# A coupled-oscillator and GRU recurrence: three-term sums in PSUM, the linear parts on GpSimd, and six GRU pairs between low and high products

**Profiler page.** One profiled execution on the slowest core, in us unless ns is written; L12 is line 12 of the kernel. 1 busy time (PEld: TensorE's weight loads), 2 busy tenths in 40 slices (PEclk: granted clock), 3 DMA queues, 4 the chain that ended last, 5 costly groups with the idle time before them and its releaser, 6 DMA issues. The chain is left out here.

```text
span 6814.7 us, 334114 instructions
## 1 busy us (share of the span) xinstructions
PE 5756.0 (84%) x135392; PEld 4526.4 (66%) x135392; DVE 4841.4 (71%) x28956; ACT 2955.3 (43%) x14239; POOL 1930.4 (28%) x6505
## 2 busy tenths in 40 slices
PE   4888888888888888888888888577777799999599
PEld 3888888888888888888888888322223455555244
DVE  6877888787877878788888787355553677777733
ACT  2444444444444444444444444243431455555311
POOL 2333333333333333333333333100001333333300
PEclk9999999999999999999999999888887899999799
DMA  2000000000000000000000000000000344444200
GB/s 107 5 5 5 5 5 5 5 5 5 5 5 5 5 5 5 5 5 5 5 5 5 5 5 5 12 11 17 19 19 38 72 85 84 77 85 72 73 6 18
DMA packets 330111, 156.06 MB, mean 23 GB/s; under 512 B 281280, under 2 KB 318144, under 8 KB 327360
## 3 DMA queue, kind: packets, MB, share of 16 engines
q1 hardware_dynamic: 328512, 133.42, 8.7%
HBM read 49.47 MB, written 4.19 MB: 8 GB/s over the span
## 5 line engine op out<-in xcount | busy, mean ns | idle before, releaser
L220 ACT ACTIVATE tanh_parts<-state 128x8 f16<-128x8 f32 x4096 | 850.3, 209 | 1628.8 <-DVE state L435 1357.5
L130 PE MATMUL osc0a<-tanh_parts,coupling_lo 128*128 128x4 f16 x8192 | 554.8, 168 | 461.8 <-ACT tanh_parts L220 252.6
L156 PE MATMUL gates<-h_parts,w_hh_lo 128*128 128x8 f16 x24576 | 814.9, 168 | 50.7 <-DVE h_parts L314 36.9
L156 PE MATMUL gates<-h_parts,w_hh_hi 128*128 128x8 f16 x24576 | 811.3, 168 | 20.9 <-issue 14.8
L156 PEld LDWEIGHTS gates<-h_parts,w_hh_lo 128*128 128x128 f16 x24576 | 737.2, 104 | 90.6 <-DVE h_parts L314 38.3
L130 PEld LDWEIGHTS osc0a<-tanh_parts,coupling_lo 128*128 128x128 f16 x8192 | 471.8, 105 | 486.6 <-issue 276.2
L156 PEld LDWEIGHTS gates<-h_parts,w_hh_hi 128*128 128x128 f16 x24576 | 739.9, 104 | 28.1 <-issue 28.0
L130 PE MATMUL osc1a<-tanh_parts,coupling_lo 128*128 128x4 f16 x8192 | 560.1, 167 | 57.6 <-issue 27.3
L130 PE MATMUL osc1b<-tanh_parts,coupling_lo 128*128 128x4 f16 x8192 | 551.5, 166 | 30.0 <-issue 29.5
L130 PE MATMUL osc0b<-tanh_parts,coupling_lo 128*128 128x4 f16 x8192 | 548.9, 166 | 0.0
L362 DVE SCALAR_TENSOR_TENSOR p_rate<-state 128x16 f32<-128x16 f32 x2048 | 358.2, 175 | 248.4 <-issue 180.2
(11 more groups left out here) (270 smaller groups left out, 15535.5 us busy)
## 6 DMA issues: line engine op xcount, KB each, us to landing
l_w_head<-in_qkv_w SPq DMA_DIRECT2D x48, 256.0 KB, 3.4
l_stage<-in_w SPq DMA_DIRECT2D x8, 1024.0 KB, 5.2
l_q_stack<-l_more_prob SPq DMA_DIRECT2D x192, 32.0 KB, 1.9
l_k_stack<-l_more_prob SPq DMA_DIRECT2D x192, 32.0 KB, 1.8
l_ada_w<-in_ada_w SPq DMA_DIRECT2D x1, 6144.0 KB, 17.4
x_time_major<-in_x SPq DMA_DIRECT2D x1, 4096.0 KB, 12.5
l_w_head<-in_out_w SPq DMA_DIRECT2D x16, 256.0 KB, 4.6
l_probT<-l_prob_parts SPq DMA_TRANSPOSE x256, 3.1
```

The lines of the kernel that those rows point to most:

```text
L130: r = nc.tensor.matmul(PL[s % 2][h][:, col:col + cols], w[:, k, m * P:(m + 1) * P], TX[s % 2][:, k, 0:cols], start=first[h], stop=last, sk ...
L156: r = nc.tensor.matmul(PG[:, m * 8:m * 8 + 8], WH[w][:, k, m * P:(m + 1) * P], HX[:, k, :], start=(n == 0), stop=(n == len(gru_list) - 1), ...
L220: nc.scalar.activation(TX[s % 2][:, a:b, 0:B], kcols(q, a, b).rearrange("p (k b) -> p k b", b=B), ACT.Tanh).then_inc(c["hi_ready"], 1)
```

**Starting point.**

- median of 3 runs: 6787.22 us (6786.25 to 6787.25)
- the profiled execution's own time: 6816.72 us
- its span: 6814.7 us
- TensorE matmul busy: 5756.0 us (84%), 135392 matmuls
- VectorE busy: 4841.4 us (71%), 28956 instructions
- ScalarE busy: 2955.3 us (43%)
- GpSimd busy: 1930.4 us (28%), 6505 instructions
- from 1000 to 4000 us: granted TensorE clock: 1.00 of full speed
- from 2000 to 3000 us: TensorE, VectorE, ScalarE, GpSimd busy: 867, 792, 475, 344 us

**Reference program.**

```python
def _derivative(q, p, drive, coupling, bias):
    i_couple = jnp.tanh(q) @ coupling.T
    dq = q - q ** 3 / 3.0 - p + drive + i_couple + bias
    dp = EPSILON * (q + ALPHA - BETA * p)
    return (dq, dp)

def _rk4_step(q, p, drive, coupling, bias):
    dq1, dp1 = _derivative(q, p, drive, coupling, bias)
    dq2, dp2 = _derivative(q + 0.5 * DT * dq1, p + 0.5 * DT * dp1, drive, coupling, bias)
    dq3, dp3 = _derivative(q + 0.5 * DT * dq2, p + 0.5 * DT * dp2, drive, coupling, bias)
    dq4, dp4 = _derivative(q + DT * dq3, p + DT * dp3, drive, coupling, bias)
    q_next = q + DT / 6.0 * (dq1 + 2 * dq2 + 2 * dq3 + dq4)
    p_next = p + DT / 6.0 * (dp1 + 2 * dp2 + 2 * dp3 + dp4)
    return (jnp.clip(q_next, -CLAMP, CLAMP), jnp.clip(p_next, -CLAMP, CLAMP))
...
def cell(h, x):                       # the GRU, on x after the first layer
    gi = x @ W_ih + b_ih
    gh = h @ W_hh + b_hh
    i_r, i_z, i_n = jnp.split(gi, 3, axis=-1)
    h_r, h_z, h_n = jnp.split(gh, 3, axis=-1)
    r = jax.nn.sigmoid(i_r + h_r)
    z = jax.nn.sigmoid(i_z + h_z)
    n = jnp.tanh(i_n + r * h_n)
    h_new = (1.0 - z) * n + z * h
...
x = x + _L0_cond_ref(cond_2048, cond_2048, x, L0_cond_coupling, L0_cond_bias)
x = x + _L1_cond_ref(cond_2048, x, L1_cond_W_ih, L1_cond_W_hh, L1_cond_b_ih, L1_cond_b_hh)
```

**Modification.** The oscillator's state is held multiplied by 256 over the stage's step size. One stage's sum then has three terms of equal weight, which stand side by side in PSUM: the high product, the low product, and a term `PRE` that VectorE writes there. One `tensor_reduce` for each half adds them, where two chained operations did. The linear terms of all four stages and of the new `p` are gathered in a tile `LIN` of 5 x 16 columns, by GpSimd, with a product by constant coefficients and a sum for every part that comes in. After the last stage the tanh reads the sum as it is, and the clipped state is written by one operation behind it. The oscillator's PSUM is no longer doubled. Of the GRU's matmuls, six each are issued between the low and the high products of stages 1 and 2, and 30, 27 and 27 behind the products of stages 0, 1 and 2. The input product is spread over all eight time steps, with 18 matmuls in each. Parts of the diff with no bearing on the steady state are left out.

```diff
+SUM = [WSCALE / h for h in STEP]
...
+def linear_parts():
+    unit = [tuple(float(i == j) for j in range(5)) for i in range(5)]
+    p1, q = unit[0], unit[1:]
+    b = EPS_P * STEP[0]
+    p2 = combine((1 - b * BETA, p1), (b, q[0]))
+    p3 = combine((1, p1), (b, q[1]), (-b * BETA, p2))
+    p4 = combine((1, p1), (2 * b, q[2]), (-2 * b * BETA, p3))
+    d = EPS_P * STEP[3]
+    rest = [combine((-WSCALE, p1)),
+            combine((SUM[1], q[0]), (-WSCALE, p2)),
+            combine((SUM[2], q[0]), (-WSCALE, p3)),
+            combine((-SUM[3] / 3, q[0]), (SUM[3] / 3, q[1]), (2 * SUM[3] / 3, q[2]), (-WSCALE, p4)),
+            combine((WSCALE, p1), *((WSCALE * d * m, q[i]) for i, m in enumerate((1, 2, 2, 1))),
+                    *((-WSCALE * d * BETA * m, v) for v, m in ((p1, 1), (p2, 2), (p3, 2), (p4, 1))))]
+    held = (WSCALE, SUM[3], SUM[0], SUM[1], SUM[2])
+    return [[r[i] / held[i] for r in rest] for i in range(5)]
...
+    LIN = [sb(f"linear{z}", [P, 5, S]) for z in range(2)]
+    PART = sb("linear_part", [P, 5, S])
+    COEF = [sb(f"coef{i}", [P, 5, S]) for i in range(4)]
+    PS, PNEW = sb("p_state", [P, S]), sb("p_new", [P, S])
...
+    OSC = ps("osc", [P, 3 * 512])
...
+    OUT = [OSC[:, 0:512].rearrange("p (t x) -> p t x", t=2), OSC[:, 1024:1536].rearrange("p (t x) -> p t x", t=2)]
+    PRE = OSC[:, 512:1024].rearrange("p (h x) -> p h x", h=2)[:, :, 0:HC]
+    TERMS = [OSC[:, 768 * h:768 * (h + 1)].rearrange("p (t x) -> p x t", t=3)[:, 0:HC, :] for h in range(2)]
...
+    GRU_BETWEEN, GRU_AFTER = (0, 6, 6, 0), (30, 27, 27, 0)
+    GI_STEP = len(gi_list) // CH
...
+    def pe_low(z, s):
+        c, prev = sets[z], sets[1 - z]
+        def mm(m, k, start):
+            h, col = m // HB, m % HB * B
+            nc.tensor.matmul(OUT[h][:, 0, col:col + B], C[1][:, k, m * P:(m + 1) * P], TX[s % 2][:, k, 0:B],
+                             start=start, stop=False, skip_group_check=True)
+        nc.tensor.wait_ge(c["hi_ready"], 2 * s + 1)
+        for h in range(2):
+            if h == 1:
+                nc.tensor.wait_ge(*((c["q_ready"], 2 * s) if s else (prev["q_ready"], 8)))
+            for k in range(*half[0]):
+                for m in range(*half[h]):
+                    mm(m, k, k == 0 and m == half[h][0])
+        nc.tensor.wait_ge(c["hi_ready"], 2 * s + 2)
+        for k in range(*half[1]):
+            for m in range(K):
+                mm(m, k, False)
...
+    def pe_high(z, s):
         c = sets[z]
...
         nc.tensor.wait_ge(c["lo_ready"], s + 1)
-        for a, b in half:
-            for m in range(a, b):
+        for h in range(2):
+            for m in range(*half[h]):
                 for k in range(K):
-                    r = mm(m, k, C[0], 2 * B, last=(k == K - 1 and m == b - 1))
+                    col = m % HB * B
+                    r = nc.tensor.matmul(OUT[h][:, :, col:col + B], C[0][:, k, m * P:(m + 1) * P],
+                                         TX[s % 2][:, k, :].rearrange("p (t b) -> p t b", t=2), start=False,
+                                         stop=(m == half[h][1] - 1 and k == K - 1), skip_group_check=True)
             r.then_inc(c["mm_done"], 1)
...
+        for m, w, x, k in gi_list[i * GI_STEP:(i + 1) * GI_STEP]:
+            r = nc.tensor.matmul(PI[m // 4][:, (m % 4) * CH * B:(m % 4 + 1) * CH * B],
+                                 WI[w][:, k, m * P:(m + 1) * P], XH[x][:, k, ds((chunk - 1) * CH * B, CH * B)],
+                                 start=(w == x == k == 0), stop=(w == 1 and k == K - 1))
+        if i == CH - 1:
...
+            done = 0
             for s in range(4):
-                pe_osc(z, s)
-                if s < 3 and gru:
-                    pe_gru(z, 32 * s, 32 * s + 32)
+                pe_low(z, s)
+                if gru and GRU_BETWEEN[s]:
+                    pe_gru(z, done, done + GRU_BETWEEN[s])
+                    done += GRU_BETWEEN[s]
+                pe_high(z, s)
+                if gru and GRU_AFTER[s]:
+                    pe_gru(z, done, done + GRU_AFTER[s])
+                    done += GRU_AFTER[s]
...
+                q = Q[s][z] if s else RAW
+                held = SUM[s - 1]
...
                     nc.scalar.activation(TX[s % 2][:, a:b, 0:B], kcols(q, a, b).rearrange("p (k b) -> p k b", b=B),
-                                         ACT.Tanh).then_inc(c["hi_ready"], 1)
+                                         ACT.Tanh, scale=1 / held).then_inc(c["hi_ready"], 1)
...
+                nc.scalar.activation(T32[:, :], q[:, :], ACT.Tanh, scale=1 / held).then_inc(c["t32_ready"], 1)
...
+                    nc.scalar.wait_ge(prev["clipped"], 1)
+                nc.scalar.activation(SQ[:, :], Q[s][z][:, :], ACT.Square,
+                                     scale=(WSCALE / 3 / held ** 3) ** 0.5).then_inc(c["sq_ready"], 1)
+                if s == 0:
+                    nc.scalar.mul(QOUT[:, :], Q[0][z][:, :], 1 / held).then_inc(c["out_ready"], 1)
...
+    def pool_add_part(z, n, q, first):
+        wide = lambda x: x.unsqueeze(1).to_broadcast([P, 5 - first, S])
+        nc.gpsimd.tensor_tensor(PART[:, first:5, :], wide(q[:, :]), COEF[n][:, first:5, :], ALU.mult
+                                ).then_inc(sets[z]["lin"], 1)
+        nc.gpsimd.wait_ge(sets[z]["lin"], 2 * n - 1)
+        nc.gpsimd.tensor_tensor(LIN[z][:, first:5, :], LIN[z][:, first:5, :], PART[:, first:5, :], ALU.add
+                                ).then_inc(sets[z]["lin"], 1)
+    def pool_start_linear(z, done):
+        c = sets[z]
+        nc.gpsimd.tensor_tensor(LIN[1 - z][:, :, :], PS[:, :].unsqueeze(1).to_broadcast([P, 5, S]), COEF[0][:, :, :],
+                                ALU.mult).then_inc(c["lin"], 1)
+        nc.gpsimd.wait_ge(c["lin"], done + 1)
+        nc.gpsimd.wait_ge(c["drive_ready"], 1)
+        nc.gpsimd.tensor_tensor(LIN[1 - z][:, 0:4, :], LIN[1 - z][:, 0:4, :],
+                                DRIVE[1 - z][:, :].unsqueeze(1).to_broadcast([P, 4, S]), ALU.add
+                                ).then_inc(c["lin"], 1)
...
+            nc.gpsimd.wait_ge(prev["lin"], 8)
...
+            pool_add_part(z, 1, Q[0][z], 1)
...
+            nc.gpsimd.wait_ge(c["q_ready"], 2)
+            nc.gpsimd.wait_ge(c["lin"], 2)
+            pool_add_part(z, 2, Q[1][z], 2)
+            nc.gpsimd.wait_ge(c["q_ready"], 4)
+            nc.gpsimd.wait_ge(c["lin"], 4)
+            pool_add_part(z, 3, Q[2][z], 3)
+            nc.gpsimd.wait_ge(c["p_new"], 1)
+            nc.gpsimd.tensor_scalar(PS[:, :], PNEW[:, :], WSCALE * (CLAMP - ALPHA / BETA),
+                                    WSCALE * (-CLAMP - ALPHA / BETA), ALU.min, ALU.max).then_inc(c["p_ready"], 1)
             nc.gpsimd.wait_ge(c["p_ready"], 1)
...
+            pool_start_linear(z, 6)
...
+        halves = lambda x: x[:, :].rearrange("p (h x) -> p h x", h=2)
+        def tanh_low(s):
+            nc.vector.wait_ge(c["t32_ready"], s + 1)
+            nc.vector.tensor_tensor(TX[s % 2][:, :, B:2 * B], T32[:, :].rearrange("p (k b) -> p k b", b=B),
+                                    TX[s % 2][:, :, 0:B], ALU.subtract).then_inc(c["lo_ready"], 1)
+        def cube(s):
+            rate = ((SUM[0] + WSCALE) / SUM[3], WSCALE / SUM[0], WSCALE / SUM[1], (SUM[3] / 3 + WSCALE) / SUM[2])[s]
+            nc.vector.wait_ge(c["sq_ready"], s + 1)
+            stt(CUBE[:, :], SQ[:, :], rate, Q[s][z][:, :], ALU.subtract, ALU.mult).then_inc(c["cube_done"], 1)
+        def without_product(s):
+            nc.vector.wait_ge(c["cube_done"], s + 1)
+            if s == 0:
+                nc.vector.wait_ge(prev["lin"], 8)
+            else:
+                nc.vector.wait_ge(c["lin"], 2 * s)
+            nc.vector.tensor_tensor(PRE, LIN[z][:, s, :].rearrange("p (h x) -> p h x", h=2), halves(CUBE),
+                                    ALU.subtract).then_inc(c["pre_ready"], 1)
+        def add_up(s, i):
+            out = RAW if s == 3 else Q[s + 1][z]
+            if i == 0:
+                nc.vector.wait_ge(c["pre_ready"], s + 1)
+            nc.vector.wait_ge(c["mm_done"], 2 * s + 1 + i)
+            nc.vector.tensor_reduce(kcols(out, *half[i]), TERMS[i], AX.X, ALU.add).then_inc(c["q_ready"], 1)
...
+                stt(DRIVE[1 - z][:, :], at(t + 1), WSCALE, biasq[:, :], ALU.mult, ALU.add).then_inc(c["drive_ready"], 1)
...
                 gru_part(update)
...
+                tanh_low(s)
                 gru_part(update)
...
+                cube(s)
+                gru_part(update)
+                without_product(s)
+            elif s < 3:
+                tanh_low(s)
+                cube(s)
+                without_product(s)
+                if s == 2:
+                    nc.vector.wait_ge(c["lin"], 4)
+                    nc.vector.sem_clear(ranges[1 - z])
...
+                nc.vector.wait_ge(c["lin"], 6)
+                nc.vector.wait_ge(c["q_ready"], 6)
+                stt(PNEW[:, :], Q[3][z][:, :], COEF_P, LIN[z][:, 4, :], ALU.mult, ALU.add).then_inc(c["p_new"], 1)
+                tanh_low(s)
```

(104 more changed lines are left out.)

108 lines of the change are left out of this document (13 added, 95 removed).

**Effect.** Run time went down by 2.9%.

The changed kernel takes 6593.37 us (median of 4 runs, 6578.3 to 6600.35) against 6786.74 us before (4 runs). The ratio is 0.9714, with a 95% interval of 0.9695 to 0.9733, so 193 us are won. The forecast was 6540 us, within 6440 to 6670 us: the time lies inside the range, and a fifth of the forecast gain (53 us) is missing.

The account below looks back on a forecast made before the run. TensorE was taken to set the pace except at the turn between time steps. Issuing the GRU run about 0.5 us earlier in 512 steps saves 256 us, perhaps slightly more in stage 3: 6540 us, 6440 to 6670 in 8 of 10 cases.

Parts of the forecast that it names:

- stages 0 to 2 win next to nothing: Stages 0 to 2: all 242 matmuls stay and GRU matmuls already cover the VectorE and ScalarE chain, so nothing is won.
- the gain lies at the turn: From stage 3 to the next step's stage 0: GRU run issued about 0.5 us earlier, 256 us over 512 steps.
- one reduce and no clip let stage 0's low products start 0.28 us earlier: At the turn: one reduce and no clip take about 0.28 us off the start of the low products.
- a shorter queue on VectorE takes another 0.2 us off the way to the high products and the GRU run: At the turn: 0.2 us less wait for the tanh difference and the new GRU state.
- GpSimd stays within the step: GpSimd in each step: eight wide operations of 0.28 to 0.5 us, about 5.3 us with narrow ones and gaps.
- the 6950 us of a GpSimd that holds up the loop: Strongest opposing case: repeated reads cost GpSimd 0.7 us an operation, 8.5 us a step; chance of slower 0.05.
- stage 3 might give a little more: Stage 3: the wait for the low products may shrink, a little gain beyond the 256 us, without a size.
- the input matmuls now fit under every turn: At every turn: 18 input matmuls (0.49 us) fit, where 36 filled half the turns and left the others bare.

**Why the prediction was right in its direction and short by a fifth of the gain.**

The main cause of the gain is the one reduce in place of two chained operations, where TensorE has nothing else to issue: at the turn between two time steps, and in stage 3. With two chained sums put back, and all else of the change kept, the kernel took 6872 us, 271 us more than the changed kernel and 1.1% more than the kernel before. The other parts are smaller. With both tanhs of a new step made to wait for the one clip behind both sums, the kernel lost 89 us; the clip of the kernel before stood in each half by itself, so its own price isn't shown. The spread of the input product is worth 45 us. GpSimd's new work costs 49 us (the kernel without it). The kernel with the six pairs moved back behind the products was some 20 us faster, which the intervals don't tell from nothing. The parts don't add up to the whole; that this is because they share one chain is argued, not shown.

**That stages 0 to 2 win next to nothing held.** GRU matmuls cover the chain there before and after: with the pairs moved back and the runs at 32 again the kernel took 6579 us, 0.3% less than with them. In stages 1 and 2 the changed kernel's matmuls follow one another at 27 ns without a gap, outside the places where TensorE waits for instructions.

**That the gain lies at the turn held; its size did not.** The forecast was that one reduce and no clip let stage 0's low products start 0.28 us earlier. The traces show 0.17 us for a turn with 36 input matmuls under it (0.97 to 0.80) and 0.28 for a bare one (1.08 to 0.80). I had taken the filled turn's 0.97 for both, and expected the chain to end at 0.69.

By the traces, what holds the turn at 0.80 us is the place of the gate work in VectorE's program; no run moved it. One gate operation waits for ScalarE's sigmoid. Before, it stood behind the first sums; the change put it in front of the first reduce. In the trace the first half of the product ends at 2005.56 + 7 x 0.027 + 0.168 = 2005.92, and the reduce started at 2006.31, right behind that gate operation. So the way from the first sum to the first tanh shrank from 0.64 to 0.21 us, but the first sum starts 0.32 us after TensorE's last issue and not 0.04 (0.15 on a bare turn) (medians over all turns: 0.33 after the change, 0.15 before). In the traces of the changed kernel and its variants the first sum starts 0.09 us behind the start of that gate operation. GpSimd makes the gate work later still: its operation of 80 columns runs from 2005.43 to 2005.78, the term of stage 3 (2005.49) therefore takes 0.32 us instead of 0.18, and the gate work stands behind it. Without GpSimd's wide operations the turn takes 0.69 us. With the six pairs moved back it takes 0.67, though all of GpSimd's work is done there. What the turn would take with the reduce in front of that gate operation is open.

**That a shorter queue on VectorE takes another 0.2 us off the way to the high products and the GRU run failed.** This is the step that missed. VectorE's queue did become shorter, but from the low to the high products the time grew from 0.58 to 0.67 us. The queue was not what the tanh difference waited for: before and after, it starts 0.03 us after the end of ScalarE's tanh. And it takes 0.31 us instead of 0.18, because GpSimd's first wide product starts 0.04 us ahead of it. From the high products to the GRU run 0.14 us were won (2.15 - 1.53 = 0.62 before, 1.95 - 1.47 = 0.48 now), which is the part for the new GRU state. Up to the GRU run that makes 0.20 to 0.33 us instead of 0.5. One wait that holds GpSimd's product back until the tanh difference is written gives 0.54 us from low to high and a kernel of 6522 us, at 0.9648 of the kernel before instead of 0.9714. These 45 us are near the 53 that the prediction was off, but they only undo the loss: the 0.2 us are not won there either.

**That GpSimd stays within the step held, and was the wrong question.** Its operations of 64 and 80 columns take 0.32 to 0.36 us, within the estimate of 0.28 to 0.5, and the 6950 us of a GpSimd that holds up the loop stayed away. I asked only whether GpSimd would be too slow, and not which operation of VectorE would stand beside each of its own.

**That stage 3 might give a little more held.** Its low products took 0.53 us up to the high ones before and 0.43 now (medians of the undisturbed steps), the full pace. Averaged over all steps from 1000 to 3900 us, a step became 0.41 us shorter (8.16 to 7.75). Of this 0.29 lie between stage 3's last issue and the GRU run of stage 0, 0.09 in stage 3, and 0.03 in the rest. The profiled executions differ by 238 us, the timed medians by 193; the profile of the kernel before was 30 us slower than its timed runs.

**That the input matmuls now fit under every turn held:** with 36 of them in four of eight steps the ratio was 0.9781 instead of 0.9714.

**What to carry to other kernels.**

Look for the place where the bounding engine has nothing left to issue, and count the dependent operations there, for each half that the next product waits for; one operation taken out of the chain was worth 271 us here. Of the 10,700 instructions that VectorE lost, 4,096 are these; with them put back and the other 6,600 still gone, the kernel was slower than the kernel before. Look also at what stands in front of the first operation on the path, and at what that waits for: here a finished product lay 0.39 us until VectorE had issued a gate operation that waited for ScalarE. When work moves from VectorE to GpSimd, don't only add up GpSimd's time: lay its operations against the two-operand operations of VectorE that are on the path, and let them start behind those. Matmuls without a dependence were worth most here in equal portions, one under each turn.

**What the runs showed of the hardware that I had not expected.**

**VectorE and GpSimd take turns.** The tanh difference, an operation of VectorE with two SBUF operands, ends about 30 ns behind GpSimd's operation when it starts while GpSimd works. So does the term of stage 3: 2007.09 + 0.31 = 2007.40 against 2007.05 + 0.32 = 2007.37, and 2005.81 against 2005.78. In the changed kernel's trace from 1000 to 4000 us, 1064 tanh differences started so; their median took 0.23 us, and 99 in 100 ended at least 22 ns behind it; the 483 others had a median of 0.175 us. Reduces, which read PSUM, took 0.18 us either way. By the Trainium skill, "SBUF — State Buffer", section "SBUF: two separate sides", the two engines share a port pair as an exclusive lock, which a VectorE operation with two SBUF inputs needs as well when GpSimd's operation reads SBUF, and whoever starts first holds it for the whole instruction. The trace agrees on the order: none of the 1064 ended ahead of GpSimd's operation. But they ended a median of 27 ns behind it, and not the 175 ns that one takes alone, so the price of the meeting above is 0.13 us and not the whole length.

**TensorE waits for instructions at fixed places.** Every loop iteration of eight steps (about 62 us) begins with a stop of some 3.5 us at the branch, which makes some 165 of the 240 us below. Behind it, short waits put down to "issue" come at places 128 matmuls apart in the instruction stream. The page has 1165 fetches with 19.09 MB, which is 16 KB each, and one arrives every 3.5 to 4 us. Two kernels with shorter undisturbed turns had more of these waits: 240 us from 1000 to 4000 us in the changed kernel, 269 with the pairs moved back, 292 without GpSimd's wide operations; but only 229 in the fastest, with the one wait added. So they took back part of what the shorter turn gave in two runs. In the fastest, the turn is as long as in the changed kernel. What decides when a fetch arrives was not tried, and why the kernel without the wide operations is no faster than the one that only delays one of them is shown only so far as that it waits longer for instructions.

**VectorE's shorter program is no longer fetched in each iteration.** A second queue carries instructions too, in packets of 8 KB; its line on the page of the changed kernel:

```profile
q14 instruction: 65, 0.53, 0.0%
```

Before, it had 434 packets (3.56 MB), six of them within the 62 us from 2000 us, where the changed kernel has none. That these packets are VectorE's program is borne out by the run with the two chained sums: it adds 4,096 instructions to VectorE's 18,227 and leaves the other engines' counts as they were, and the queue had 372 packets again. VectorE then waits some 3 us for instructions at the branch, before the change as well:

```profile
DVE p_rate L362 <- issue: 129.6, 44, 3.2
```

These are 129.6 us from 1000 to 3900 us, against 16.4 in the changed kernel. TensorE stops at the same place for 3.5 us in all of them, so no run shows that VectorE's stop costs the kernel time. With the two sums, the two steps on either side of the branch took only 0.4 us more than in the changed kernel, of 4.3 in an iteration.
